# Two copies in place of four for the sums that a graph layer scatters into DRAM

## The diff under test

There are two copies of `sums`. Tiles 0 and 2 add to the first, tiles 1 and 3 to the second. So tile 2's scatter waits until tile 0's of the same step has landed, tile 3's for tile 1's, and tile 0's and 1's for tile 2's and 3's of the step before. Two copies are zeroed, fetched and added up in place of four; the two separate folds of `stage_last_sums` are gone.

```diff
-        sums = [nc.dram_tensor(f"sums{t}", (N + DUMP, MW), F32).ap() for t in range(T)]
+        sums = [nc.dram_tensor(f"sums{t}", (N + DUMP, MW), F32).ap() for t in range(2)]
...
-        got = cut(acc, 0, BN, T, GB, MW)
+        got = cut(acc, 0, BN, 2, GB, MW)
...
             def fetch(g):
-                for t in range(T):
+                for t in range(2):
                     if not before(g, 1):
-                        sp.wait_ge(folded, g * 3 - (2 if t == 0 else 1 if t == 2 else 0))
+                        sp.wait_ge(folded, g)
                     spread_start(sp, got[:, t, :, :],
                                  sums[t][0:N, :].rearrange("(b p) f -> p b f", p=BN)[:, bass.ds(g * GB, GB), :], got_in[t])
...
             def send(s, u, turn):
                 pool.wait_ge(placed, s + 1)
                 for t in range(T):
-                    if not before(s, 1):
-                        pool.wait_ge(landed[t], s * 16)
+                    if t >= 2:
+                        pool.wait_ge(landed[t - 2], s * 16 + 16)
+                    elif not before(s, 1):
+                        pool.wait_ge(landed[t + 2], s * 16)
                     pool.sem_inc(passed[1], 1)
-                    pool.indirect_dma_start(sums[t], bass.IndirectOffsetOnAxis(ap=where[:, u % DEEP, t:t + 1], axis=0),
+                    pool.indirect_dma_start(sums[t % 2], bass.IndirectOffsetOnAxis(ap=where[:, u % DEEP, t:t + 1], axis=0),
                                             agg[:, u % DEEP, t, 0:MW], None, compute_op=ALU.add).then_inc(landed[t], 16)
...
             def ahead(i):
...
-                for t in range(T):
+                for t in range(2):
                     act.dma_start(sums[t].rearrange("n w -> (n w)")[bass.ds(i * n_sum - n_sum, n_sum)].rearrange("(p w) -> p w", w=500),
                                   zero[0:n_sum // 500, :]).then_inc(s_cleared, 16)
...
             def stage_last_sums(g):
 
-                for a, n in ((0, 1), (2, 2)):
-                    for t in (a, a + 1):
-                        dve.wait_ge(got_in[t], g * 32 + 32)
-                    tt(got[:, a + 1, :, :], got[:, a + 1, :, :], got[:, a, :, :], ALU.add).then_inc(folded, 1)
+                for t in range(2):
+                    dve.wait_ge(got_in[t], g * 32 + 32)
                 if not before(g, 1):
                     dve.wait_ge(s_at[1], g * GB)
-                dve.wait_ge(folded, g * 3 + 2)
-                a, c = got[:, 1, :, :], got[:, 3, :, :]
+                a, c = got[:, 0, :, :], got[:, 1, :, :]
```

More of the change, by code:

```diff
@@ L338, in gnn_kernel @@
         landed = [sem(f"landed{t}") for t in range(T)]
-        got_in = [sem(f"got_in{t}") for t in range(T)]
+        got_in = [sem(f"got_in{t}") for t in range(2)]
         folded = sem("folded")
@@ L527, in _ @@
             sp.wait_ge(s_ef, 16 * NB)
-            sp.wait_ge(s_cleared, 16 * T * (NB + 1) + 16)
+            sp.wait_ge(s_cleared, 32 * (NB + 1) + 16)
             sp.wait_ge(s_efok, 1)
@@ L612, in send @@
                 for t in range(T):
-                    if not before(s, 1):
-                        pool.wait_ge(landed[t], s * 16)
+                    if t >= 2:
+                        pool.wait_ge(landed[t - 2], s * 16 + 16)
+                    elif not before(s, 1):
+                        pool.wait_ge(landed[t + 2], s * 16)
                     pool.sem_inc(passed[1], 1)
-                    pool.indirect_dma_start(sums[t], bass.IndirectOffsetOnAxis(ap=where[:, u % DEEP, t:t + 1], axis=0),
+                    pool.indirect_dma_start(sums[t % 2], bass.IndirectOffsetOnAxis(ap=where[:, u % DEEP, t:t + 1], axis=0),
                                             agg[:, u % DEEP, t, 0:MW], None, compute_op=ALU.add).then_inc(landed[t], 16)
-            pool.wait_ge(s_cleared, 16 * T * (NB + 1) + 16)
+            pool.wait_ge(s_cleared, 32 * (NB + 1) + 16)
             turns(send, pool, UL, NSTEP, 0)
@@ L1021, in between @@
                 node_prep_group(1, g)
-            act.wait_ge(s_cleared, 16 * T * (NB + 1) + 16)
+            act.wait_ge(s_cleared, 32 * (NB + 1) + 16)
             act.wait_ge(s_tailw, 16 * (T + 3))
```

## The program it belongs to

```python
def _L1(node_feature, edge_attr, edge_feature, ...):
    s, v = ...                                   # node features times weights
    sh1 = SQRT3 * rhat                           # from edge_attr
    w = relu(edge_feature @ W_fc1) @ W_fc2
    w0, w1, w2, w3, w4 = split(w, [64, 128, 160, 192])
    xs, xv = s[dst], v[dst]
    tp = concatenate([w0 * xs, w3 * (xv . sh1), w1 * xs * sh1, w2 * xv, w4 * cross(xv, sh1)])
    agg = segment_sum(tp, src, num_segments=N) / 32.0
    ...                                          # products with weights, silu, gates
x = layernorm(x + L0(x, ...))
x = layernorm(x + L1(x, ...))
```

## Where the time went without the edit

| What | Value |
|---|---|
| Time, median of 3 runs | 3691.15 us (3686.2 to 3695.56) |
| The profiled execution's own time | 3702.61 us |
| Its span in the profile | 3700.9 us |
| Mean granted TensorE clock | 0.914 of full speed |
| Busy: TensorE, VectorE, ScalarE, GpSimd | 2879.6, 2365.8, 1927.2, 2305.8 us |
| 2600 to 3000 us (layer 1's edges): TensorE, VectorE, ScalarE, GpSimd | 330.5, 253.3, 298.2, 286.6 us of 400 |
| the same stretch: granted clock, share of the DMA engines, their rate | 0.99, 1.03, 177 GB/s |
| 3600 to 3701 us (last groups): TensorE, VectorE, ScalarE | 29.0, 36.3, 21.1 us of 101 |

### One profiled run, no edit

The page is one execution under the profiler, slowest core; times in us unless marked ns, Lnnn a source line. Parts: engine busy times, 40 slices in busy tenths (PEclk is TensorE's granted clock), DMA queues, the critical chain, the costliest instruction groups (busy, mean ns, idle before and its releaser), DMA issues.

```text
span 3700.9 us, 68996 instructions
## 1 busy us (share of the span) xinstructions
PE 2879.6 (78%) x11356; PEld 1560.0 (42%) x11356; DVE 2365.8 (64%) x5623; ACT 1927.2 (52%) x6100; POOL 2305.8 (62%) x1670
## 2 busy tenths in 40 slices
PE   2678888888888888978888888888888888888442
PEld 1444444444444444853343433434334334334132
DVE  5078887878888886326566666666666666666333
ACT  2533333333333332227677777777777777777322
POOL 0078878788777885006677777777777777777500
PEclk9999999999999998559999999999999999999755
DMA  4643344444444434019999999999999999999954
GB/s 104 181 108 93 96 105 104 108 104 104 107 107 106 106 92 54 9 38 161 166 178 175 175 178 177 179 176 177 178 178 177 176 173 178 178 177 175 163 125 103
DMA packets 459676, 504.06 MB, mean 136 GB/s; under 512 B 117696, under 2 KB 442797, under 8 KB 459109
## 3 DMA queue, kind: packets, MB, share of 16 engines
q0 software_dynamic: 159744, 272.74, 46.9%
q1 hardware_dynamic: 278444, 176.24, 20.1%
q10 hardware_dynamic: 21446, 54.64, 4.4%
HBM read 257.16 MB, written 271.82 MB: 143 GB/s over the span
## 4 chain that ended last, share of the span: by engine, by line
DMA 22%; PE 11%; issue 9%; ACT 6%; POOL 5%; DVE 4%; SPq 2%; ACTq 1%; DVEq 0%; POOLq 0%
DMA sums<-acc,where 19%; PE pq L629 7%; POOL sums L616 5%; PE pw L629 4%; ACT two L914 3%; DMA acc<-sums 2%; ACT st L932 1%; ACT acc L926 1%; DVE one L1274 1%; SPq L374 1%; DVE acc L1264 1%; PE pq L661 0%; SPq L508 0%; DVE acc L1376 0%; SPq L522 0%
## 5 line engine op out<-in xcount | busy, mean ns | idle before, releaser
L616 POOL DMA_INDIRECT sums<-acc,where x832 | 1298.0, 1560 | 741.6 <-issue 390.4
L605 POOL DMA_INDIRECT one<-table,one x832 | 1007.0, 1210 | 442.5 <-issue 208.8
L629 PE MATMUL pq<-acc,one 128*128 128x484 f32 x1664 | 864.3, 602 | 272.5 <-ACT acc L926 272.5
L914 ACT ACTIVATE two<-st,sh_r 128x160 f32<-128x160 f32 x2496 | 886.6, 422 | 26.5
L629 PE MATMUL pq<-two,one 128*125 128x449 f32 x1664 | 733.9, 587 | 4.3 <-DVE two L1218 4.3
L629 PE MATMUL pw<-fc,hT 64*128 64x192 f32 (+1 forms) x3328 | 437.3, 381 | 194.3 <-DVE two L1218 194.0
L1230 DVE COPY acc<-pq 128x484 f32<-128x484 f32 x208 | 137.6, 662 | 667.3 <-DMA sums<-acc,where 458.2
L629 PEld LDWEIGHTS pq<-acc,one 128*128 128x128 f32 x1664 | 257.5, 191 | 523.5 <-ACT acc L926 519.2
L629 PEld LDWEIGHTS pw<-fc,hT 64*128 64x128 f32 x3328 | 294.7, 198 | 379.7 <-DVE two L1218 220.2
L629 PEld LDWEIGHTS pq<-two,one 128*125 128x125 f32 x1664 | 317.4, 201 | 322.7 <-issue 315.6
L898 ACT ACTIVATE one<-pw,one 128x96 f32<-128x96 f32 x832 | 215.7, 342 | 312.7 <-PE pw L629 280.9
(11 more groups left out here) (199 smaller groups left out, 3273.3 us busy)
## 6 DMA issues: line engine op xcount, KB each, us to landing
one<-ids SPq DMA_DIRECT2D x416, 128.0 KB
one<-table SPq DMA_DIRECT2D x416, 80.0 KB
one<-ordered SPq DMA_DIRECT2D x416, 64.0 KB, 3.9
ordered<-in_edge_attr ACTq DMA_DIRECT2D x25, 1000.0 KB, 6.7
sums<-sT ACTq DMA_DIRECT2D x100, 234.4 KB
acc<-sums SPq DMA_DIRECT2D x20, 1050.0 KB
one<-table,one POOLq DMA_INDIRECT x832
sums<-acc,where POOLq DMA_INDIRECT x832, 6.1
```

The source lines that it names most:

```text
L605: pool.indirect_dma_start(gath[:, u % SL, t * F:(t + 1) * F], None, table0, bass.IndirectOffsetOnAxis(ap=i_ap, axis=0)).then_inc(gathered[ ...
L616: pool.indirect_dma_start(sums[t], bass.IndirectOffsetOnAxis(ap=where[:, u % DEEP, t:t + 1], axis=0), agg[:, u % DEEP, t, 0:MW], None, com ...
L629: return nc.tensor.matmul(o, l, r, start=start, stop=stop)
L914: last = nc.scalar.activation(gsh[:, u2 % 2, t, m * F:(m + 1) * F], xs[:, u2 % 2, t, :], ACT.Copy, scale=sh_r[:, bass.ds(s2 * (T * 3) + (t ...
```

## On the chip

The edit cost 18.8% of the run time.

The kernel takes 4382.7 us (median of 4 runs, 4380.0 to 4386.51) in place of 3690.88: 1.1875 times the time of before, with a 95% interval of 1.1855 to 1.1896. The profiled execution has a span of 4378.1 us, 677.2 us more than before's 3700.9. Lines 616 and 914 of before are 618 and 916 now.

The account below looks back on a forecast made before the run. The prediction took layer 1's chain of scatter landings and restarts on GpSimd and its DMA queue as the bound: 3691 + 620 for longer steps - 60 behind the last scatter = about 4250 us, 8 times in 10 between 4080 and 4450.

Parts of the forecast that it names:

- the form of the sum: Layer 1's scatter stage: a step is at least two landings and two restarts, 2 x (5.6 + 0.28) = 11.8 us.
- The restart: Layer 1's scatters on GpSimd: the next issue begins 0.28 us after a landing, read in the drain.
- The landing: Layer 1's scatters: 5.6 us with two in flight, taken between 5.38 us in the drain and the median of 6.1.
- the 620 that were forecast: Layer 1's scatter stage: 208 steps, each 3.0 us longer than before, add about 620 us.
- up to three scatters in flight: Layer 1's stage before the change: with landings of median 6.1 us, no landing holds GpSimd up for long.
- What is given back: Behind the last scatter: five groups each save half a fetch wait and a fold, together about 60 us.
- The fold's 2.67 us a group: Behind the last scatter: each of five groups loses a fold of 2.67 us, part of about 12 us saved.
- the halved clearing in layer 0: Layer 0's zeroing of the copies: lies off the path behind the forecast time, so no saving was counted.
- The TensorE clock: TensorE in the longer pauses: a lower clock could add to the forecast time; no size given.
- The strongest way to no slowdown: Layer 1's scatters: landings drop to 4.1 us, two fit the present step, leaving 3631 us; faster 0.02, same 0.01.

## Looking back

### Why the prediction was right, and which terms were off

**The main cause.** A step of layer 1's stage went from 8.7 us to 12.5 us because GpSimd's scatters became one chain: two landings and two restarts to a step. A landing is the time from a scatter's start until it has landed, a restart the time from there until the scatter that waited for it starts. That it is the wait, and not the sharing of a copy, is shown by the kernel with four copies and each scatter waiting for the one two places ahead: 4466.12 us, and 2585.1 us from first to last scatter, against 2587.2 with the change and 1810.6 before. With four copies and waits three places ahead it took 3858.83 us, 9.50 us a step.

**The direction and the form of the sum.** The forecast was a slowdown to 4250 us, within 4080 to 4450, because the third scatter of a step would wait for the first one's landing and the next step's first for the third's. It came to 4382.7 us. The chain of waits of the changed kernel consists of these pieces: from 2600 to 3000 us landings make up 337 of the 400 us, and 49 of the 60 intervals between two of them are one restart. In the others GpSimd's own issue of a scatter comes in; there is nothing of VectorE or TensorE. VectorE no longer ends any of GpSimd's waits from 1700 to 4100 us.

**The restart was the mis-sized term.** The prediction took 0.28 us from a landing to the next issue, from a place in the drain of the kernel before. Measured behind a landing in the changed kernel it is 0.78 us: 0.04 us for GpSimd's wait and its increment of a semaphore, and then about 0.75 us before the scatter starts. Two of them in 208 steps make 2 x 0.50 x 208 = 208 us more than forecast, the largest error of the sum. The place that was read had no real wait in it: in GpSimd's timeline of the kernel before (start us, us, what, idle before) the scatter at 3462.25 follows the one ahead of it at the same 0.30 us as the scatters that wait for nothing.

```profile
3460.39 1.55 POOL L616 DMA_INDIRECT sums<-acc,where  x1 [0.30 <-issue]
3462.25 1.55 POOL L616 DMA_INDIRECT sums<-acc,where  x1 [0.30 <-DMA sums<-acc,where]
3464.11 1.99 POOL L616 DMA_INDIRECT sums<-acc,where  x1 [0.30 <-issue]
```

A figure close to the right one stood in the trace of before: in the stage, VectorE's computation of the rows that the scatters go to (start us, us, what) is what really ends a wait, and the next scatter starts well behind it.

```profile
2607.18 0.21 DVE L1301 SCALAR_TENSOR_TENSOR where<-later,lane,src_f 128x4 int32<-128x4 f32 x1
```

It ends at 2607.39, and the scatter that waits for it starts at 2608.27, 0.88 us later.

**The landing was sized nearly right.** 5.6 us was taken, and the chain of the changed kernel has a mean of 5.53 us between 2600 and 3000 us, which is 2 x 0.07 x 208 = 29 us less. With 5.53 and 0.78 us the step is 12.6 us, where 11.8 was forecast and about 12.45 measured over the whole stage; where the chain passes through the issue of one more scatter it is a little faster than two landings and two restarts. From first to last scatter it became 776.6 us longer, in place of the 620 that were forecast. In the profiled executions the whole is 677.2 us longer, where 620 - 60 = 560 were forecast: 157 us more in the stage and 40 less ahead of it. The prediction also counted up to three scatters in flight in the kernel before. With 1.85 us from one to the next and a median landing of 6.1 us, the fourth starts 5.55 us after the first, so at times there were four.

**The part in it of SyncE's loads.** In each step SyncE also loads edge features, ids and table blocks. The landing is not one number. Of the 61 on the chain of the changed kernel 29 have a mean of 4.78 us and 32 a mean of 6.22. With fixed target rows and all of SyncE's loads the changed kernel took 4420.85 us, and the landings on its chain had a mean of 5.62 us; with the same table of rows and the loads cut to 8 of 128 partitions it took 4176.89 us, with a mean of 4.91 us and none above 5.28. So in this pair some 244 us of the time come from the loads that run beside the scatters. With only the loads of features and table blocks cut it took 4364.65 us, and the mean was 5.42 us; the broadcast of the ids is what is left, and it wasn't cut by itself. VectorE's work isn't the reason: with three quarters of its products for the messages taken away its busy time fell from 176.6 to 109.1 us of 400, and the mean landing stayed at 5.56 us.

**What is given back.** 60 us were forecast behind the last scatter; 59.3 us were found in the two traces, and 63 us by fetching only two copies in the otherwise unchanged kernel. The fold's 2.67 us a group are gone as forecast, but the agreement of the rest is partly luck. A later fetch fell from 18.66 to 11.70 us, by 7.0 and not by half, 9.3 us. What made up for it the sum had not priced: from the last piece of the layernorm to the fetch, where SyncE issues the transfers, it was 6.8 us before (start us, us, what) and is 3.1 us now.

```profile
3598.87 0.91 DVE xn L1324 x3
...
3606.56 18.66 DMA acc<-sums
```

The prediction put the halved clearing in layer 0 off the path, and that step missed: the changed kernel reached its first scatter at 1638.4 us, 40.1 us earlier than before. In one profile each, the five kernels here that clear two copies reach it at 1638.4 to 1654.1 us (mean 1647), the four that clear four copies at 1659.0 to 1678.5 us (mean 1668). So the clearing gave back some 20 us. From 500 to 1450 us VectorE's waits for the gathers of layer 0 are shorter now, 126.3 against 149.4 us; that the clearing's writes delayed the gathers is argued from this and wasn't tried by itself.

**The TensorE clock.** It fell from 0.99 to 0.80 in the stage, which the prediction named as a risk. It goes with the longer pauses of TensorE and added nothing that is seen: the chain of waits in the stage holds no piece of TensorE. In the run with the loads cut and fixed rows, whose landings are short, it was 0.88.

**The strongest way to no slowdown**, landings of 4.1 us once fewer are in flight, was not met. Landings did get shorter with fewer in flight, from a median of 6.1 us before to a mean of 5.53 on the chain of the changed kernel, and to 4.91 with SyncE's loads cut, but the smallest that is placed in the stage is 4.4 us, and the restarts come on top.

### What to carry to other kernels

Where each transfer of a queue must wait for one k places ahead of it, k transfers take about one landing and one restart (here 12.45 us for four scatters with k = 2, 9.50 with k = 3); compare that with the step before anything is saved on buffers. Read the restart behind a wait that really held the engine up, and check that by the idle time: the pause of an engine that was only just in time is no restart. Of a landing look at more than the median: what else is loaded in the same step can lengthen some of them, and a chain adds up those that are on it.

### What the runs showed of the hardware

- A scatter that adds 128 rows of 1,920 bytes to DRAM had landed 4.3 us after its issue at best in the changed kernel. On the chains of waits it took a mean of 4.91 us with two in flight and the loads beside it cut to 8 of 128 partitions, 5.53 with two in flight and the loads, 6.54 with three. By the section "Anatomy of one DMA — SWDGE (gpsimd) path" of the Trainium skill's page DMA: Bandwidth & Descriptors, 245,760 bytes would take an estimated 2.0 + 0.56 = 2.6 us; the 4.3 us and more of this adding scatter differ from that, and the measurement decides.
- In these kernels GpSimd starts a scatter 0.78 us after a landing that it had to wait for, and 0.30 us after the end of its last instruction when it didn't have to wait.
- A 21 GB/s lower rate (123 to 102) by smaller loads of features and table blocks left the mean landing on the chain at 5.42 us, against 5.53. With the broadcast of the ids cut too (88 GB/s, fixed rows) it was 4.91. So the rate alone doesn't set it.
